# Additive attention: eight loop turns of four batches become one stream of 32, and the exponentials take the maximum as bias and give their sum

**Trace summary.** How to read it: one execution, slowest core, us unless ns; L and a number is a source line. 1 busy time by engine, 2 the same in 40 slices (tenths; PEclk the granted TensorE clock), 3 DMA queues, 4 the chain that set the end, 5 groups by cost and what they waited for, 6 DMA issues and landing times. The chain is left out here.

```text
span 6078.8 us, 164755 instructions
## 1 busy us (share of the span) xinstructions
PE 4948.0 (81%) x61363; PEld 3112.6 (51%) x61363; DVE 4734.2 (78%) x9229; ACT 3930.7 (65%) x11573; POOL 2713.4 (45%) x1990
## 2 busy tenths in 40 slices
PE   3665899989988998899899989997954946888875
PEld 2222455555555555555555555554743735555543
DVE  3777899689968996899689969996778745888864
ACT  3775788578857885788578848884432513777751
POOL 4766344344434443444344434443000034999960
PEclk8777999999999999999999999998986967999987
DMA  1000444334424442444244424441000021000000
GB/s 48 2 2 1 111 119 116 83 102 118 118 77 106 116 116 78 107 118 115 75 109 117 118 69 116 118 117 44 1 28 1 0 44 37 0 0 0 0 0 14
DMA packets 304540, 404.56 MB, mean 67 GB/s; under 512 B 95343, under 2 KB 124229, under 8 KB 304070
## 3 DMA queue, kind: packets, MB, share of 16 engines
q1 hardware_dynamic: 302022, 397.05, 24.8%
q0 software_dynamic: 2304, 4.74, 0.2%
HBM read 33.54 MB, written 9.47 MB: 7 GB/s over the span
## 5 line engine op out<-in xcount | busy, mean ns | idle before, releaser
L1241 POOL TENSOR_TENSOR p_sq<-p_qn,p_tabB 128x512 f32<-128x512 f32 x768 | 1359.6, 1790 | 1697.5 <-DVE p_qn L939 1697.5
L1146 ACT ACTIVATE ps<-ps,p_nm 128x64 f32<-128x64 f32 x3072 | 892.0, 296 | 237.2 <-DVE p_nm L957 236.5
L726 PE MATMUL ps<-p_wqkv,p_zT 128*128 128x512 f32 x1536 | 766.5, 622 | 167.7 <-DVE k_z L975 165.1
L1146 ACT ACTIVATION_READ_ACCUMULATOR ps<-ps,p_nm 128x1 f32 x3072 | 663.3, 216 | 0.0
L917 DVE TENSOR_REDUCE p_ss<-p_sq 128x16 f32<-128x1024 f32 x384 | 467.4, 1217 | 58.2 <-ACT p_sq L1124 36.6
L952 DVE TENSOR_TENSOR p_rope<-p_rope,p_sq 128x1024 f32<-128x1024 f32 x384 | 471.2, 1227 | 37.3 <-POOL p_sq L1241 9.7
L939 DVE TENSOR_TENSOR p_qn<-ps,p_rn 128x1024 f32<-128x1024 f32 x384 | 468.1, 1219 | 25.1 <-issue 24.5
L726 PEld LDWEIGHTS ps<-p_wqkv,p_zT 128*128 128x128 f32 x1536 | 265.4, 193 | 433.7 <-issue 428.1
L945 DVE TENSOR_TENSOR p_rope<-p_qn,p_tabA 128x1024 f32<-128x1024 f32 x384 | 470.4, 1225 | 13.1
L1120 ACT COPY p_vx<-ps 128x512 f32<-128x512 f32 x768 | 461.6, 601 | 29.0 <-PE ps L732 24.6
L740 PE MATMUL ps<-k_ident,p_rope 128*128 128x128 f32 x3072 | 420.7, 281 | 66.9 <-DVE p_rope L952 42.8
(11 more groups left out here) (436 smaller groups left out, 10591.4 us busy)
## 6 DMA issues: line engine op xcount, KB each, us to landing
p_vwin<-p_vx SPq DMA_DIRECT2D x2304, 128.0 KB
p_vwin<-p_vx SPq DMA_DIRECT2D x768, 64.0 KB
p_wqkv<-in_L_ffn_Wqkv_dram SPq DMA_DIRECT2D x18, 512.0 KB
p_fz<-k_z SPq DMA_DIRECT2D x48, 127.0 KB
p_wo<-in_L_ffn_Wo_dram SPq DMA_DIRECT2D x6, 512.0 KB
p_sorted_x<-p_unused SPq DMA_DIRECT2D x10, 258.0 KB
p_xg<-p_sorted_x SPq DMA_DIRECT2D x10, 258.0 KB, 3.1
k_moe_w<-in_L_ffn_W_dram SPq DMA_DIRECT2D x1, 2048.0 KB
```

Source lines behind the costliest of these rows:

```text
L726: last = nc.tensor.matmul(ps[:, 2 * l + j, :], zT[p][:, :], wqkv[:, j, h, :], start=True, stop=True)
L1146: last = nc.scalar.activation(own, own, ACT.Exp, bias=nm[l][:, one], accum_out=den[l][:, one])
L1241: last = nc.gpsimd.tensor_tensor(out[:, :, :, half * H2:(half + 1) * H2], qn[l][:, :, :, (1 - half) * H2:(2 - half) * H2], bc(tabB[:, :, h ...
```

**Old kernel.**

- time, median of 3: 6066.46 us
- profiled execution, its time: 6080.59 us
- its span: 6078.8 us
- busy over the span: PE 4948.0 us (81%), DVE 4734.2 (78%), ACT 3930.7 (65%), POOL 2713.4 (45%)
- mean granted TensorE clock: 0.917
- sums on GpSimd in this phase, L497: 512 of 706 ns, 341.4 us busy
- tanh on ScalarE, L459: 256 of 1,228 ns, 308.7 us busy
- dots on TensorE, L346: 2,048 records, 225.7 us busy
- sums on VectorE, L392: 512 of 469 ns, 212.5 us busy

**Task.**

```
xn    = layernorm(x)                       # 128 x 128
feat  = xn @ W + b ;  proj = ctx @ Ws      # 128 x 128, 77 x 128
rho   = tanh(feat[:, None] + proj[None]) @ w + mask     # 128 x 77
p     = softmax(rho)
gate_w = tanh(p @ (ctx @ Wcw) + bcw) ; gate_b = tanh(p @ (ctx @ Wcb) + bcb)
x     = x + (gate_w * xn + gate_b)
```

**Change tried.** The loop is gone: the work of all 32 batches is written out as one sequence of 256 chunks, and `steps` also places the statistics, normalisation, transposes, projections and their copies of a batch among the chunks of the batches before it (negative steps). The normalised x has eight buffers instead of four, the statistics one column a batch. The inverse deviation is taken once for four batches. The projections read the kept copy of the transposed context, so ScalarE makes one copy of it and not two. The maximum is written negated and enters the exponential as its bias, one activation for each of the four groups of 77 columns, which also gives the group's sum; VectorE's subtraction of the maximum and its sum of the exponentials are left out.

```diff
-        def steps(chunk_of, ends):
-            for t in range(LANES * NCH + 1 + max(step for step, _ in ends)):
-                if t < LANES * NCH:
+        def steps(chunk_of, stages):
+            first, last = min(0, *(step for step, _ in stages)), max(step for step, _ in stages)
+            for t in range(first, B * NCH + last):
+                if 0 <= t < B * NCH:
                     chunk_of(*divmod(t, NCH))
-                for step, stage in ends:
-                    l, rest = divmod(t - NCH - step, NCH)
-                    if rest == 0 and 0 <= l < LANES:
-                        stage(l)
+                for step, stage in stages:
+                    b, rest = divmod(t - step, NCH)
+                    if rest == 0 and 0 <= b < B:
+                        stage(b % LANES, b, b // LANES + 1)
...
# TensorE
-                    for l in range(LANES):
-                        pe.wait_ge(spread_copied[l], u1)
-                        pe.wait_ge(x_done[l], u1)
...
-                    steps(dots, ((8, spread_gates),))
+                def turn(l, b, n):
+                    if b >= LANES:
+                        pe.wait_ge(x_done[l], n - 1)
+                    pe.wait_ge(xn_ready[l], n)
+                    pe.wait_ge(ctx_loaded[l], 16 * n)
+                    nc.tensor.transpose(ps[:, 2 * l, 0:128], xn[b % (2 * LANES)][:, :], k["ident"][:, :])
+                    nc.tensor.transpose(ps[:, 2 * l, 128:128 + S2], ctl[l][:, :], k["ident"][0:S2, 0:S2]).then_inc(turned[l], 1)
...
+                steps(dots, ((-9, turn), (-7, project), (NCH + 8, spread_gates)))
...
# VectorE
-                        nc.vector.tensor_reduce(nm[l][:, :], rho(l), AX.X, ALU.max).then_inc(maxed[l], 1)
-
-                    def less_largest(l):
-                        dve.wait_ge(maxed[l], u1)
-                        nc.vector.tensor_tensor(rho(l), rho(l), bc(nm[l][:, :], 2, S2), ALU.subtract).then_inc(lessened[l], 1)
+                    nc.vector.tensor_reduce(nm[l][:, :], rho(l), AX.X, ALU.max, negate=True).then_inc(maxed[l], 1)
...
-                        nc.vector.tensor_reduce(den[l][:, :], pr[l][:, :, :], AX.X, ALU.add).then_inc(weighted[l], 1)
...
-                    steps(sums, ((3, mask), (3, largest), (4, less_largest), (6, weight), (7, gather), (7, divide),
-                                 (12, copy_gates), (12, update), (13, add_to_stream)))
+                steps(sums, ((-24, statistics), (-11, normalise), (NCH + 3, mask), (NCH + 3, largest), 
+                             (NCH + 6, weight), (NCH + 7, gather), (NCH + 7, divide), (NCH + 12, copy_gates), (NCH + 12, update),
+                             (NCH + 13, add_to_stream)))
...
# ScalarE
-                        nc.scalar.copy(cols(k["ctxT"], i * LANES + l), ps[:, 2 * l, 128:128 + S2])
-                        nc.scalar.copy(ctxT[l][:, :], ps[:, 2 * l, 128:128 + S2]).then_inc(turn_copied[l], 1)
+                def turn_copy(l, b, n):
+                    act.wait_ge(turned[l], n)
+                    nc.scalar.copy(xnT[l][:, :], ps[:, 2 * l, 0:128])
+                    nc.scalar.copy(k["ctxT"][:, b, :], ps[:, 2 * l, 128:128 + S2]).then_inc(turn_copied[l], 1)
...
-                        nc.scalar.activation(pr[l][:, :, :].rearrange("p q s -> p (q s)"), ps[:, 2 * l + 1, 0:Q * S2],
-                                             ACT.Exp).then_inc(expd[l], 1)
+                    act.wait_ge(maxed[l], n)
+                    for q in range(Q):
+                        last = nc.scalar.activation(pr[l][:, q, :], rho(l)[:, q, :], ACT.Exp, bias=nm[l][:, q:q + 1],
+                                                    accum_out=den[l][:, q:q + 1])
+                    last.then_inc(expd[l], 1)
...
-                    steps(tanhs, ((4, exponent), (7, gate)))
+                steps(tanhs, ((-8, turn_copy), (-5, project_copy), (NCH + 4, exponent), (NCH + 7, gate)))
...
# GpSimd
+                steps(sums, ((-20, inverse_deviation), (0, lambda l, b, n: None)))
```

More of the change, by code:

```diff
@@ L265, in additive_attention @@
         m = Buffers(nc, ctx, "p1")
-        stat, mv, ve, rstd = m.lanes("stat", [128, 6]), m.lanes("mv", [128, 2]), m.lanes("ve", [128, 1]), m.lanes("rstd", [128, 1])
-        xn, xnT = m.lanes("xn", [128, 128]), m.lanes("xnT", [128, 128])
-        ctl, ctxT = m.lanes("ctl", [S2, 128]), m.lanes("ctxT", [128, S2])
+        stat, mv, ve, rstd = m.sb("stat", [128, B, 6]), m.sb("mv", [128, B, 2]), m.sb("ve", [128, B]), m.sb("rstd", [128, B])
+        xn, xnT = m.lanes("xn", [128, 128], n=2 * LANES), m.lanes("xnT", [128, 128])
+        ctl = m.lanes("ctl", [S2, 128])
         featT, proj = m.lanes("featT", [128, 128]), m.lanes("proj", [128, S2])
@@ L275, in additive_attention @@
         passed = m.sem("passed")
-        ctx_loaded, ctx_free = m.sems("ctx_loaded"), m.sems("ctx_free")
-        stats, moments, var_eps, rstd_ready, xn_ready = (m.sems(n) for n in ("stats", "moments", "var_eps", "rstd", "xn"))
+        ctx_loaded = m.sems("ctx_loaded")
+        stats, moments, var_eps, rstd_ready = (m.sem(n) for n in ("stats", "moments", "var_eps", "rstd"))
+        xn_ready = m.sems("xn")
         turned, turn_copied, projected, proj_copied = (m.sems(n) for n in ("turned", "turn_copied", "projected", "proj_copied"))
@@ L280, in additive_attention @@
         rho_ready = m.sems("rho_ready")
-        masked, maxed, lessened, expd, weighted, gathered, scaled, gates, spread_ps, spread_copied, updated, x_done = (
-            m.sems(n) for n in ("masked", "maxed", "lessened", "expd", "weighted", "gathered", "scaled", "gates", "spread_ps",
+        masked, maxed, expd, weighted, gathered, scaled, gates, spread_ps, spread_copied, updated, x_done = (
+            m.sems(n) for n in ("masked", "maxed", "expd", "weighted", "gathered", "scaled", "gates", "spread_ps",
                                 "spread_copied", "updated", "x_done"))
@@ L312, in _ @@
             def _(sp):
-                with sp.Fori(0, ITERS) as i:
-                    u1 = sp.snap(i + 1)
-                    for l in range(LANES):
-                        sp.wait_ge(ctx_free[l], u1)
-                        sp.dma_start(ctl[l][:, :], a["ctx_1024"][bass.ds(i * LANES + l, 1), :, :].rearrange("b s d -> (b s) d")
-                                     ).then_inc(ctx_loaded[l], 16)
+                for b in range(B):
+                    l, n = b % LANES, b // LANES + 1
+                    if b >= LANES:
+                        sp.wait_ge(turned[l], n - 1)
+                    sp.dma_start(ctl[l][:, :], a["ctx_1024"][b:b + 1, :, :].rearrange("b s d -> (b s) d")).then_inc(ctx_loaded[l], 16)
             @block.tensor
@@ new lines, in turn, with project @@
+                def turn(l, b, n):
+                    if b >= LANES:
+                        pe.wait_ge(x_done[l], n - 1)
[3 more added lines that the diff above has]
+                    nc.tensor.transpose(ps[:, 2 * l, 128:128 + S2], ctl[l][:, :], k["ident"][0:S2, 0:S2]).then_inc(turned[l], 1)
+                def project(l, b, n):
+                    pe.wait_ge(turn_copied[l], n)
+                    nc.tensor.matmul(ps[:, 2 * l, 0:128], k["L0_W"][:, :], xnT[l][:, :], start=True, stop=True)
+                    for j, w in enumerate(("L0_Ws", "Wcw", "Wcb")):
+                        last = nc.tensor.matmul(ps[:, 2 * l, 128 + j * S2:128 + (j + 1) * S2], k[w][:, :], k["ctxT"][:, b, :],
+                                                start=True, stop=True)
+                    last.then_inc(projected[l], 1)
@@ new lines, in dots @@
+                def dots(b, c):
+                    l, n = b % LANES, b // LANES + 1
+                    pe.wait_ge(tanhed, b * NCH + c + 1)
+                    for kk in range(4):
+                        last = nc.tensor.matmul(ps[32 * kk:32 * kk + 32, 2 * l + 1, 0:Q * S2], k["wpad"][:, 31 - c:63 - c],
+                                                ring[c % RING][:, :, kk, :], start=(c == 0), stop=(c == NCH - 1))
+                    if c == NCH - 1:
+                        last.then_inc(rho_ready[l], 1)
+                        pe.wait_ge(rho_ready[l], n)
+                        pe.sem_inc(dotted, 1)
+                    else:
+                        last.then_inc(dotted, 1)
@@ L363, in _, with spread_gates @@
+                def spread_gates(l, b, n):
+                    pe.wait_ge(gates[l], n)
+                    for q in range(Q):
+                        last = nc.tensor.matmul(ps[:, 2 * l, 0:2], spread[:, q, :], g[l][:, :, q], start=(q == 0), stop=(q == Q - 1))
+                    last.then_inc(spread_ps[l], 1)
+                steps(dots, ((-9, turn), (-7, project), (NCH + 8, spread_gates)))
             @block.vector
             def _(dve):
[L365 to L368, removed]
@@ L369, in _ @@
                 dve.sem_inc(dotted, RING)
[L370 to L401, removed]
-                        nc.vector.tensor_reduce(nm[l][:, :], rho(l), AX.X, ALU.max).then_inc(maxed[l], 1)
-                    def less_largest(l):
```

(159 more changed lines are left out.)

**Predicted.** ScalarE was taken to bound the first phase: 32 batches of 13.2 us (422), a head of 10 and a tail of 9 make 441 us instead of 511, 70 less. Predicted 5,996 us, between 5,965 and 6,028.

**After the run.** The kernel now needs 1.5% less time.

The changed kernel takes 5982.04 us (median of 4 runs, 5976.08 to 5982.63), 87 us less than the kernel before beside it (6069.51 us); the ratio is 0.985, with a 95% interval of 0.9834 to 0.9867. The forecast was 5,996 us, 70 us less.

A forecast was written before the change was run, and what follows sets the result against it.

The forecast's parts named there:

- The main cause: First phase: ScalarE waits 21 us a turn between loop turns; seven of the eight gaps go, about 150 us.
- What moves onto ScalarE: First phase, per batch: four exponentials take 1.2 us, 0.9 more; copies after transposes and projections add 0.3 and 0.4 us.
- The pace of ScalarE: Inside a loop turn: ScalarE sets the pace, 13 tanhs in 16.00 us, 1.23 each; the changed batch becomes 12.2 us.
- ScalarE's waits in the stream: First phase as one stream: ScalarE's waits for TensorE's transposes and projections add 1.0 us a batch.
- less VectorE work lies off the path: First phase: leaving out VectorE's subtraction and sum of exponentials was off the path and given no time.

**Why the prediction was nearly right, and where it was wrong.**

**The main cause, right.** The gain comes from the seven gaps between the eight turns of the loop, in which ScalarE stood while one batch's tail and four batches' statistics, transposes and projections ran by themselves. The forecast read 21 us a turn, some 150 us in all, less what moves into the stream. With the stream alone, and the exponentials left as they were, the kernel took 5994.42 us against 6065.23, 71 of the 87 us, and the first phase fell from 510.5 to 448.8 us. In the whole change the phase fell to 426.3 us and ScalarE's waits in it from 143.3 to 62.5 us. With the order of the work kept and only the loop written out, the phase fell by 4.5 us: it is the order that pays, not the missing loop. The stream could have paid more: with the exponentials as before and the hold-up of VectorE removed (below), the phase took 390.9 us, 120 us less than the kernel before.

**What moves onto ScalarE, right.** Four exponentials with accumulated sums were priced at 1.2 us from a later phase, in place of 0.31; they took 1.20 us. With the other hold-up removed (below), new against old exponentials differ by 29.1 us in the phase, and 32 x 0.9 is 28.8.

**The pace of ScalarE, mis-sized.** The forecast took 1.23 us for a tanh, since 13 of them followed each other in 16.00 us with no idle time before them, and called ScalarE the pace of the loop. In the stream three tanhs start 1.12 us apart. What was read as ScalarE's cost was GpSimd's pace: 8 chunks of its two sums are 10.7 us, and the batch took 10.64. In the trace the first six of those 13 tanhs start 1.12 to 1.13 us apart, fed from a full ring, and the last six 1.33 us, the time of two sums of GpSimd; a tanh's record is 1.23 us long, so only 0.10 us lies between them, too little to be listed as a wait. And with only the new exponentials put into the loop, 0.9 us a batch more for ScalarE, the batch still took 10.66 us. A batch without waits is 11.38 us and not 12.2, 0.8 us less in each of 32, or 26 us; 10 us more of waits (next point) leave the 15 us by which the phase (426.3 us) came in under the forecast of 441. The two errors partly cancelled, so the nearness of the number (5982.04 us against 5,996) is in part luck. The Trainium skill, "ScalarE: Activation LUTs", section "What ACT_TABLE_LOAD costs", gives for an activation with immediate scale and bias 186 ns plus 0.833 ns an element, with 93 ns of overlap back to back: an estimate of 1,119 ns for 1,232 elements. The trace agrees, at 1.12 us.

**ScalarE's waits in the stream, about right.** The forecast added 1.0 us a batch for ScalarE's waits for TensorE. The 32 batches run from the first tanh at 81.33 us to the gates behind the last tanh at 489.06, 12.7 us each, so 1.3 over the dense 11.38. Of the 42.0 us that ScalarE waited from 95 to 470 us, 35.7 were for TensorE's projections and transposes and 6.3 for VectorE's sums. The first go with TensorE's low clock, as forecast: the granted clock was 0.80 in the mean from 110 to 460 us, going between the full 2.4 GHz and half of it, and a batch at a clock of 0.97 took 11.38 us, its neighbour at 0.60, with the projections at the low one, 14.54. Taking the copy of the projections two chunks later did not bring it back (5980.18 us, phase 426.9): 25.6 us of waits before the copy vanished, but those before tanhs rose from 6.3 to 23.4 and the tanhs between them started less densely, as the makers of the sums still waited for TensorE to free the ring.

**The step that failed: "less VectorE work lies off the path".** The forecast gave no worth to the two operations that the new exponentials take off VectorE. In the stream they lay on the path. With VectorE's subtraction and sum of the exponentials put back, ScalarE had 0.9 us a batch less to do, and the phase was 22.5 us longer, the kernel 12 us slower (5994.42 against 5982.04). The cause was not their 0.96 us a batch as such but VectorE's normalisation, which is held up while GpSimd runs sums without a break: one that needs 0.35 us lasted 6.03, and 62.7 us went into 29 of them. In the loop none ran beside GpSimd's sums, only beside its one-column operations for the inverse deviation, and it took 346 ns every time; the stream put it among the sums. With the lighter VectorE of the changed kernel two of 32 lasted long (7.04 and 4.92 us) and ScalarE waited 6.3 us for VectorE; with 0.96 us more a batch eight did (5.8 to 6.5 us), and ScalarE waited 40.6 us. That the load makes the long ones more frequent is what the two runs show; how it does so isn't shown. With the normalisation done by an operation that reads one operand from PSUM, 342 ns each time, the old exponentials gave 5952.47 us (phase 390.9) and the new ones 5983.06 (phase 420.0). So the new exponentials gained 12 us only because they took load off a VectorE that was held up, and the same change had brought the hold-up in; without it they lose 31 us. In the loop, alone, they gained nothing (6066.2 against 6065.23).

**What stays open.** The phases whose code is the same differ by up to 38 us between profiled runs of different builds; writing out the loop came with 27 us less in the kernel and only 4.5 in the phase, and why the rest ran faster wasn't settled. It is also open why the new exponentials alone made the loop's phase 8 us longer (518.8 against 510.5 us), and what ends a long hold-up of the normalisation (last section).

**What to carry to other kernels.**

Engine time without recorded idle is not yet the engine's cost: three instructions fed from a full buffer give the cost, a steady row at another engine's pace gives that engine's pace. The test is to give the engine a little more work: if the batch takes as long as before, it had room. When stages are spread into a stream, ask of each one which engine now runs beside it: here a 0.35 us operation of VectorE became up to 7.0 us beside GpSimd, and another form of it, with a small copy a batch, was worth 42 us of the kernel's time beside the old exponentials and nothing beside the new ones. Price the two halves of a change apart, and once more with the new bottleneck removed: half of this one looks like a gain of 12 us and is a loss of 31 once the hold-up is gone.

**What the runs showed of the hardware that was not expected.**

A two-scalar operation of VectorE from SBUF to SBUF (fp32, 128 columns, 0.35 us by itself) can wait for far more than the instruction of GpSimd that is running. Beside GpSimd's sums it mostly ended about 0.08 us after the end of one of them, so that it lasted 0.72 us in the median, in the changed kernel as in the stream with the old exponentials. But ten of the 64 in these two runs lasted 4.9 to 7.0 us. In the stream with the old exponentials the one begun at 291.45 us ended at 297.48, after a row of ten sums of about 0.67 us each, when GpSimd had stopped for want of a buffer. A stop isn't always needed: in the changed kernel one lasted 4.92 us and ended while GpSimd went on with its sums.

```profile
265.70 7.36 POOL L488 TENSOR_TENSOR p_ring<-p_featT,p_proj 128x308 f32<-128x308 f32 x11
...
266.90 4.92 DVE L374 TENSOR_SCALAR p_xn<-k_x,p_mv,p_rstd 128x128 f32<-128x128 f32 x1
```

Sums of VectorE with one operand in PSUM ran beside GpSimd at their usual 0.47 us, and so did the same normalisation with one operand in PSUM (339 to 348 ns in all 32). The Trainium skill, "SBUF — State Buffer", section "SBUF: two separate sides", describes an exclusive lock on ports that VectorE and GpSimd share, held for a whole instruction, with the other engine fully blocked. The trace agrees on the block, and mostly on its length: the operation ended with the sum that was running. But the longest wait went over eleven instructions of GpSimd (7.04 us), and there the measurement decides.
